# The first slots' scalings, row sums and a fourth slot of gathers, placed in the block of the last normalisation

### What is the reference?

```python
h = h + _L1_attn_ref(_layernorm(h, axis=-1), ...)      # causal ReLU attention
h = h + _L1_ffn_ref(_layernorm(h, axis=-1), ...)       # the last normalisation feeds this

# inside _L1_ffn_ref
q = (x @ Wq).reshape(b, n, HEADS, DIM) * DIM ** (-0.5)
kv_scores, indices = _pk(x, Wq_pk, pk_keys)            # top 16 of 64 x 64 keys, softmax over the 16
ind = indices + offsets[None, None, :, None]
k = jnp.einsum('bnhk,bnhkd->bnhd', kv_scores, keys_table[ind])
v = jnp.einsum('bnhk,bnhkd->bnhd', kv_scores, values_table[ind])
sim = jnp.einsum('bihd,bjhd->bhij', q, k)
...
```

### What was edited?

The row sums and scalings of slots 0 and 1 leave the plan of the last block. ScalarE does the scalings after its last copy in the block of the normalisation, VectorE the sums after the normalisation's arithmetic there, and GpSimd issues the 16 gathers of slot 3 (`range(RING, RING + 1)`) in that block too. The last block's GpSimd program begins with slot 4.

```diff
--- before.py
+++ after.py
@@ -542,7 +542,7 @@
                     ending(dve)
 
         def norm_block(name, c, src, affines, add_to=None, load=(), transpose=True, fetch=None, arrived=None,
-                       beside=None, sq=None, tp=None, pairs=range(TILES // 16)):
+                       beside=None, sq=None, tp=None, closing=None, pairs=range(TILES // 16)):
 
 
 
@@ -642,6 +642,8 @@
                     for k, g in enumerate(groups):
                         act.wait_ge(s_tr, groups0 + k + 1)
                         nc.scalar.activation(xT[0:D, g * CH:(g + 1) * CH], tp[g % 2][0:D, :], ACT.Copy).then_inc(s_cp, 1)
+                if closing:
+                    closing(act)
 
             if transpose:
                 @block.tensor
@@ -1074,8 +1076,6 @@
                 for k, step in enumerate(todo):
                     beside[start + k * (end + 1 - start) // len(todo)].append(step)
         out = list(beside[-1])
-        for g in range(AHEAD):
-            out += [("scale", g, 0), ("scale", g, 1), ("mix", g)]
         out += [("keys", 0)]
         pending, summing = [], []
 
@@ -1778,6 +1778,7 @@
 
     first = [step for step in plan.early if step[0] not in ("similar", "weigh")]
     parts = BT
+    ahead = [(step, g, *half) for g in range(AHEAD) for step, half in (("scale", (0,)), ("scale", (1,)), ("mix", ()))]
 
     with ExitStack() as cc:
         relu_attention(cc, 1, *relu, beside=lambda pool: pool_program(pool, range(RING)), opening=(fold, fold_out),
@@ -1786,13 +1787,15 @@
                        closing=lambda act: scalar_program(act, [("weigh", 0)]))
 
     with ExitStack() as cc:
-        norm_block("n5", cc, h[:, :, :], [None], sq=prob[0][:, :].rearrange("p (t d) -> p t d", d=D), tp=tp, pairs=(1,))
+        norm_block("n5", cc, h[:, :, :], [None], sq=prob[0][:, :].rearrange("p (t d) -> p t d", d=D), tp=tp, pairs=(1,),
+                   fetch=lambda pool: pool_program(pool, range(RING, RING + 1)), closing=lambda act: scalar_program(act, ahead),
+                   beside=(lambda sp: None, lambda dve: None, lambda dve: vector_program(dve, ahead)))
 
     block = c.enter_context(nc.Block())
 
     @block.gpsimd
     def _(pool):
-        pool_program(pool, range(RING, len(plan.gathered)))
+        pool_program(pool, range(RING + 1, len(plan.gathered)))
 
     @block.sync
     def _(sp):
```

### What does the profiler show before the change?

One profiled execution on the slowest core, in us unless ns is written; L12 is line 12 of the kernel. 1 busy time (PEld: TensorE's weight loads), 2 busy tenths in 40 slices (PEclk: granted clock), 3 DMA queues, 4 the chain that ended last, 5 costly groups with the idle time before them and its releaser, 6 DMA issues.

```text
span 4548.8 us, 69481 instructions
## 1 busy us (share of the span) xinstructions
PE 3492.9 (77%) x22028; PEld 2573.0 (57%) x22028; DVE 3086.9 (68%) x10397; ACT 2432.0 (53%) x6552; POOL 2905.3 (64%) x2938
## 2 busy tenths in 40 slices
PE   2992388577788887778888887888888777778788
PEld 1552266355555666556666665555566655556666
DVE  3334224778878888777777777777888877777742
ACT  2551222454555566556566665555566655556665
POOL 2002333556767777777777777777677777777773
PEclk9995687788889999898899999888999998989997
DMA  4000200334444444434433334444444344343331
GB/s 50 1 1 8 34 7 24 83 102 113 106 105 112 113 102 94 85 89 85 85 84 90 87 97 114 110 107 109 106 107 111 93 88 85 83 86 89 84 86 28
DMA packets 244590, 369.08 MB, mean 81 GB/s; under 512 B 63168, under 2 KB 164160, under 8 KB 244096
## 3 DMA queue, kind: packets, MB, share of 16 engines
q0 software_dynamic: 93184, 187.88, 22.4%
q1 hardware_dynamic: 151040, 176.76, 12.7%
HBM read 359.12 MB, written 5.31 MB: 80 GB/s over the span
## 4 chain that ended last, share of the span: by engine, by line
POOL 29%; PE 17%; DVE 16%; issue 12%; ACT 7%; DMA 1%; ACTq 0%; POOLq 0%; SPq 0%; DVEq 0%
POOL rowbuf L1301 29%; ACT rowbuf L1511 4%; PE dense L1376 4%; DVE acc L1737 4%; PE mix L1434 4%; DVE grown L1730 3%; DVE nearest L1691 2%; PE S L1357 1%; PE S L1408 1%; ACT grown L1492 1%; PE S L1359 1%; PE S L1361 1%; PE S L1360 1%; ACT probT L1544 1%; DVE found L1688 1%
## 5 line engine op out<-in xcount | busy, mean ns | idle before, releaser
L1301 POOL DMA_INDIRECT rowbuf<-in_memory,row x2816 | 2768.8, 983 | 1100.5 <-issue 850.1
L1730 DVE SCALAR_TENSOR_TENSOR grown<-S,grown 128x384 f32<-128x384 f32 (+1 forms) x768 | 456.1, 594 | 716.9 <-ACT grown L1492 715.9
L1511 ACT ACTIVATE rowbuf<-rowbuf,mixw 128x128 f32<-128x128 f32 x2816 | 858.9, 393 | 140.5 <-DMA rowbuf<-in_memory,row 138.7
L1376 PE MATMUL dense<-xn,grown 128*128 128x128 f32 x5120 | 813.4, 304 | 131.2 <-DVE grown L1730 128.2
L1376 PEld LDWEIGHTS dense<-xn,grown 128*128 128x128 f32 x5120 | 738.6, 216 | 192.4 <-DVE grown L1730 120.1
L1492 ACT ACTIVATE grown<-S 128x384 f32<-128x384 f32 (+1 forms) x768 | 395.5, 520 | 670.9 <-PE S L1361 669.5
L1434 PE MATMUL mix<-vals,probT 128*128 128x64 f32 x4352 | 585.2, 283 | 122.9 <-ACT probT L1544 122.5
L1737 DVE TENSOR_REDUCE acc<-rowbuf 128x128 f32<-128x2048 f32 x176 | 645.1, 3665 | 46.6 <-ACT rowbuf L1511 46.2
L1408 PE MATMUL S<-keys,qh 64*128 64x512 f32 (+3 forms) x1280 | 429.7, 632 | 293.0 <-DVE grown L1730 288.8
L1434 PEld LDWEIGHTS mix<-vals,probT 128*128 128x128 f32 x4352 | 544.5, 198 | 185.7 <-ACT probT L1544 185.7
L1544 ACT ACTIVATE probT<-tp 128x512 f32<-128x512 f32 (+3 forms) x640 | 322.3, 532 | 188.4 <-PE tp L1426 187.7
(11 more groups left out here) (290 smaller groups left out, 4969.9 us busy)
## 6 DMA issues: line engine op xcount, KB each, us to landing
xn<-in_memory SPq DMA_DIRECT2D x256, 384.0 KB
xn<-in_memory SPq DMA_DIRECT2D x128, 512.0 KB
rowbuf<-in_memory,row POOLq DMA_INDIRECT x2816
slots_in<-xT SPq DMA_DIRECT2D x2, 640.0 KB, 7.1
xe<-slots_in SPq DMA_DIRECT2D x2, 640.0 KB, 4.8
slots_out<-ye SPq DMA_DIRECT2D x8, 160.0 KB, 1.8
w<-in_L_ffn_w SPq DMA_DIRECT2D x2, 512.0 KB, 6.2
out<-h SPq DMA_DIRECT2D x32, 32.0 KB
```

The costliest lines, as they stand in the source:

```text
L1301: pool.indirect_dma_start(rowbuf[g % RING][:, m, :], None, A["memory"], bass.IndirectOffsetOnAxis(ap=row[t % 3][:, hd, m:m + 1], axis=0)). ...
L1376: last = nc.tensor.matmul(dense[:, i * W:(i + 1) * W], grown[u % 2][:, (m * ND + i) * P:(m * ND + i + 1) * P], table(n)[:, i, j % (2 * UJ) ...
L1511: last = nc.scalar.activation(rows, rows, ACT.Copy, scale=mixw[t % 3][:, hd, m:m + 1])
L1730: nc.vector.scalar_tensor_tensor(to, S[:, b:b + wide], TOPK + 0.5, to, ALU.is_gt, ALU.mult).then_inc(s_widec, 1)
```

### How long did it take before?

| what | value |
|---|---|
| time, median of 3 | 4544.54 us (4539.91 to 4545.27) |
| the profiled execution: its time | 4550.55 us |
| the profiled execution: its span | 4548.8 us |
| busy: TensorE / VectorE / ScalarE / GpSimd | 3492.9 / 3086.9 / 2432.0 / 2905.3 us |
| indirect gathers (GpSimd, L1301) | 2816, mean 983 ns, 2768.8 us |
| scalings (ScalarE, L1511) | 2816, mean 393 ns, 858.9 us |
| row sums (VectorE, L1737) | 176, mean 3665 ns, 645.1 us |

### Faster or slower?

Slower: a run takes 0.65% more time than it did.

| kernel | median | range | runs | ratio to before, 95% interval |
|---|---|---|---|---|
| before | 4545.19 us | 4535.13 to 4554.60 | 8 | 1 |
| changed | 4578.63 us | 4558.93 to 4591.32 | 8 | 1.0065 [1.0048, 1.0083] |
| changed, a second set | 4568.25 us | 4553.12 to 4576.99 | 8 | 1.0058 [1.0039, 1.0078] |

The change makes the kernel slower: by the ratio, 29.5 us of 4545 (22 to 38) in the first set and 26 us (18 to 35) in the second. The second set stands against 31 runs of the kernel before, with a median of 4544.89 us. A ratio is an estimate from all runs and not the quotient of the two medians, which would be 1.0074 and 1.0051 (33.4 and 23.4 us).

What follows compares the result with a forecast made beforehand. The prediction took the engines' meeting before the last block, held by GpSimd's gather issuing, as the bound: opening 32.9 us later, less 8.4 saved, scores 24.5 late; 4544.5 + 24.5 gives 4569.0 us, range 4560 to 4576.

Steps and rivals of the forecast that it cites:

- Direction and mechanism: End of the normalisation's block: engines' meeting counts GpSimd's gather issuing, delaying the last block; slower by over 0.2%: 93%.
- The opening: Start of the last block: at 853.4 instead of 820.47, 32.9 us later, after 16 gathers and a 4.27 us meeting.
- the way from the end of the last issue to the opening: Meeting after GpSimd's last gather in the normalisation's block: 4.27 us, as after the previous block.
- What comes back: Last block, opening to first score matmul: 3.97 of 12.39 us stay without scalings and row sums, 8.4 us saved.
- First scores: First score matmul of the last block: at 857.4 instead of 832.86, 24.5 us late.
- That everything behind inherits the delay: Behind the first scores everything waits in order, through packed vector work and GpSimd's sixth slot, so the whole pipeline shifts.
- The sum: Whole kernel: 4544.5 plus 24.5 gives 4569.0 us, range 4560 to 4576.
- The way to the other side: Meeting doesn't wait for gathers: scores 4.6 us late, slack could swallow it, 4540 us at best; over 0.2% faster: 2%.

### Why was the prediction right, and where its terms were off?

The main cause of the slower kernel: the engines meet at the end of the normalisation's block, and the meeting waits until GpSimd has issued the 16 gathers that the change put there. These start behind the first row sum, which releases them, and take 19.67 us up to the end of the last one's issue (840.39 to 860.06). The last block opened 42.86 us after the normalisation's first instruction instead of 11.52. With those gathers alone put back into the last block it opened after 24.49 us, the first scores came 4.46 us late instead of 22.84, and the kernel took 1.0022 times the time of before, against 1.0065 with them. With half of them put back the scores came 12.23 us late, at a ratio of 1.0032.

- **Direction and mechanism: right.** Forecast was that the gathers' issuing counts in the meeting, that the opening slips, that scalings and sums hide under it, and that only part comes back. The traces show each of the four.
- **The opening, forecast 32.9 us late: 31.34 measured.** The gathers started where forecast (20.4 us after the normalisation's first instruction, and 20.36 measured) and took the 19.7 forecast. The mis-sized term is the way from the end of the last issue to the opening: taken over from the block before as 4.27 us, it was 2.83 us here.
- **What comes back, forecast 8.4 us: 8.50 measured, in part by luck.** The forecast took the way as 2.43 us up to the scalings and 1.54 us behind the first row sum, as if that sum's end released the first scores. The chain of the kernel before goes through ScalarE instead: its 32nd scaling ended at 832.34, 1.0 us behind the sum's end, and the scores started 0.52 later. Putting slot 1's scalings back made the way from opening to scores 3.83 us longer, which a path through slot 0's sum alone would not. Two errors cancelled: 9.44 us of scalings left the path instead of 8.42, and 0.94 us of it came back as steps that had passed beside them.
- **First scores, forecast 24.5 us late: 22.84 and 22.83 in two traces.** The error is the 1.44 us above, and 0.1 each at the start of the gathers and in what came back.
- **That everything behind inherits the delay: as far as the rows can be read, right.** The second tile's first gather was 23.2 us late in the first trace of the changed kernel and 23.1 in the second, for first scores 22.8 us late. It was 4.9 us late (scores 4.46) with all 16 gathers put back, 12.5 (12.23) with eight put back and 26.9 (26.65) with slot 1's scalings and sum put back. Up to the second tile's output these five traces took 2.2 to 3.1 us less from their first scores than the one trace of the kernel before (306.62 us against 309.07 in the first), but by the third tile's output three of the five took 1.5 to 2.2 us more. So it is not shown that a part of the delay is made up; from there on the differences with the clock are larger than what could be read.
- **The sum, 4569.0 us within 4560 to 4576.** Two sets of timed runs of the changed kernel gave 4578.63 and 4568.25 us. The first median lies 2.6 us above the range; 1.0065 times the 4544.54 us that the forecast started from is 4574.1, within it. The forecast added the late scores to the time and nothing else. The ratios give 29.5 and 26 us for 22.84 us late scores, with intervals that hold the 22.84; whether the rest is spread or later stages stays open. The range was 16 us wide, while two profiled executions of one and the same changed kernel differed by 38.2 us of span (4589.6 and 4551.4).
- **The way to the other side**, a meeting that doesn't wait for GpSimd, didn't come true: ScalarE stood still for 22.3 us at it. With the gathers away from it, the first scores were 4.46 us late, close to the 4.6 that was given for this case, but no slack swallowed them: the kernel stayed slower, 1.0022 [1.0005, 1.0039].

### What carries over to other kernels?

Where engines meet between blocks, work moved ahead of the meeting is free only on an engine that would be idle there and ends before the others do. Ask for each engine when its last instruction in that block is issued: here a chain of copy, scaling, row sum and 16 gathers of 1.25 us each stood ahead of a meeting that had opened 0.27 us after the last copy. An asynchronous transfer is not free there: it cost its whole issuing, and 2.2 to 2.9 us more until the others went on. And when executions of one kernel differ by 20 to 30 us, a change of 20 us is read from one span that begins and ends close around it, which here repeated to 0.01 us.

### What did the runs show of the hardware?

The way from the end of GpSimd's last gather issue to the other engines' next instruction was not constant: 2.22 us after a block with 8 gathers, 2.83, 2.84 and 2.86 after 16, and 4.27 and 4.26 after the 48 of the block before. Without gathers a meeting took 0.27 to 0.28 us. The part that grows lies in the DRAIN instruction with which GpSimd's program of the block ends. In the view of the changed kernel by source line, 840 to 864 us (nanoseconds, then the start), it is:

```profile
L1789 POOLq DRAIN  x1: 15376/15376/15376, 847.3 to 847.3; - x1
```

It ends at about 862.7 us, 2.6 us behind the last issue, and the other engines go on 0.2 us later. After 8 gathers it ended 2.0 us behind the last issue, after the 48 of the block before 4.0 us. The transfers' end does not set these lengths by itself: the last packet started 1.3, 1.5 and 1.3 us behind the end of the last issue after 8, 16 and 48 gathers, which is 1.0, 1.3 and 2.9 us before the others went on. What makes the rest grow was not tried.

The issue's end is not the transfer's. The DMA view of the changed kernel from 835 to 866 us, in 40 slices of 0.775 us, shows bytes moving up to the 35th slice (861.35 to 862.12), behind the last issue's end at 860.06:

```profile
GB/s 0 0 0 0 0 0 0 0 0 85 48 37 85 32 53 85 0 85 69 16 85 11 74 69 16 85 48 37 85 0 85 63 21 79 5 0 0 58 242 329
```

The Trainium skill, page "Perfetto Trace Analysis", section "DMA Instruction — SWDGE (GPSIMD)", states that the profile's end of such an instruction is the end of descriptor generation and not of the data's movement; this trace agrees: the last packet started at 861.6 us, 1.5 us behind that end.

Differences that went with the granted clock of TensorE were larger in a single execution than the change. The span of two profiled executions of the same program differed by 38.2 us: 9.6 of it lay ahead of the normalisation, 28.6 behind the first scores, and none in between. In the first of them TensorE was busy for 10.00 of 10 us in the stage from 100 to 110 us, at a granted clock of 0.50 (1.2 GHz). From 110 to 120 us the clock stood at 0.56 (busy 7.91 us), and from 120 to 140 us at 0.91 (busy 18.02 us). The Trainium skill, page "TensorE: Matmul & The Clock Gate", Part 1, calls the throttled clock the default state, which activity releases. The rows agree in that the clock rose while the engine was at work; in the first 10 us it had not yet risen.
